# First attention: diagonal score tiles copied out by ScalarE and masked by GpSimd instead of by a matmul

## The diff under test

The score matmul of a diagonal tile starts its bank by itself. ScalarE copies the bank to one of three new tiles `D` in SBUF, which frees the bank; GpSimd masks the copy; VectorE reduces the copy when it comes to the last tile (`kt == 0`) of the same row of tiles. On ScalarE the copies of the tiles of one step stand behind that step's exponential, on GpSimd the masks stand ahead of the next step's cut. The mask tiles and their set-up go, and `QX` now lies in `xh`. `wait_free` replaces the waits on `m_free`, since banks are now freed by two engines.

```diff
+        def diagonal(x):
+            return x[0] == "max" and x[2] == x[3]
+        order = sorted(place, key=place.get)
+        taken_by = [sum(diagonal(x) for x in order[:m + 1]) for m in range(len(order))]
+        def wait_free(eng, m):
+            if diagonal(order[m]):
+                eng.wait_ge(d_full, taken_by[m])
+            else:
+                eng.wait_ge(m_free, m + 1 - taken_by[m])
...
-            QX = [sb(f"QX{i}", [P, S], f32r) for i in range(2)]
+            QX = [xh[:, i * S:(i + 1) * S] for i in range(2)]
+            D = [sb(f"D{i}", [P, HG, P], f32) for i in range(ND)]      # ND = 3
...
@@ tensor: bank
-                        if qt == kt:
-                            nc.tensor.matmul(o, mask4[:, 1, 0:P], mask4[:, 0, :], start=True, stop=False)
                         ins = nc.tensor.matmul(o.rearrange("p (i k) -> p i k", k=P), QB[G % 3][:, qt * P:(qt + 1) * P],
-                                               KZ[G % 3][:, :, kt * P:(kt + 1) * P], start=qt != kt, stop=True)
+                                               KZ[G % 3][:, :, kt * P:(kt + 1) * P], start=True, stop=True)
...
@@ scalar
+                def keep_diagonals(t):
+                    for x in by_step[t]:
+                        if diagonal(x):
+                            n = taken_by[place[x]] - 1
+                            act.wait_ge(m_ready, place[x] + 1)
+                            if n >= ND:
+                                act.wait_ge(d_free, n - ND + 1)
+                            nc.scalar.activation(D[n % ND][:, :, :], PS[:, place[x] % TB, :].rearrange("p (i k) -> p i k", k=P),
+                                                 ACT.Copy).then_inc(d_full, 1)
+                keep_diagonals(-1)
...
                 for t in range(TOTAL):
+                    if t:
+                        keep_diagonals(t - 1)
...
@@ gpsimd
+                def mask_diagonals(t):
+                    for x in by_step[t]:
+                        if diagonal(x):
+                            n = taken_by[place[x]] - 1
+                            d_ = D[n % ND][:, :, :]
+                            pool.wait_ge(d_full, n + 1)
+                            nc.gpsimd.affine_select(out=d_, in_=d_, compare_op=ALU.is_ge, fill=MASKED, base=0,
+                                                    pattern=[[0, HG], [-1, P]], channel_multiplier=1).then_inc(d_cut, 1)
+                mask_diagonals(-1)
                 for t in range(TOTAL):
+                    if t:
+                        mask_diagonals(t - 1)
...
@@ vector: take
+                        if not diagonal(x):
+                            nc.vector.tensor_reduce(NMP[G % 2][:, :, qt, kt:kt + 1], o4, AX.X, ALU.max,
+                                                    negate=True).then_inc(m_free, 1)
+                        if kt == 0:
+                            n = taken_by[place["max", G, qt, qt]]
+                            dve.wait_ge(d_cut, n)
+                            nc.vector.tensor_reduce(NMP[G % 2][:, :, qt, qt:qt + 1], D[(n - 1) % ND][:, :, :], AX.X, ALU.max,
+                                                    negate=True).then_inc(d_free, 1)
```

More of the change, by code:

```diff
@@ L284 @@
 NPB = 12
+ND = 3
 TB = 3
@@ L325, in attention_a @@
         Wo = sb("Wo", [P, P], f32)
-        mask = sb("mask", [P, P], f32)
-        mask4 = sb("mask4", [P, 2, C], f32r)
         w_ld, tab_ld, wo_ld, one_ld, split, v_ready, filled, dve_filled, act_filled, qk_done = (
@@ L381, in _ @@
                         nc.gpsimd.memset(NMP[i][:, :, :, :], BIG).then_inc(filled, 1)
[L382 to L385, removed]
                     pool.wait_ge(w_ld, 16)
@@ L389, in _ @@
                     nc.gpsimd.tensor_tensor(Wl[:, :, :], W[:, :, :], Wh[:, :, :], ALU.subtract).then_inc(split, 1)
[L390 to L393, removed]
             def clear_queries(dve):
@@ L543, in attention_a @@
             R = [sb(f"R{i}", [P, 4, HG], f32) for i in range(4)]
-            m_ready, m_free, nm_ready, s_ready, p_ready, cut, pv_done, ot_ready, r_ready = (
-                sem(n) for n in ("m_ready", "m_free", "nm_ready", "s_ready", "p_ready", "cut", "pv_done",
+            m_ready, m_free, d_full, d_cut, d_free, nm_ready, s_ready, p_ready, cut, pv_done, ot_ready, r_ready = (
+                sem(n) for n in ("m_ready", "m_free", "d_full", "d_cut", "d_free", "nm_ready", "s_ready", "p_ready", "cut", "pv_done",
                                  "ot_ready", "r_ready"))
@@ L567, in _ @@
                     sp.wait_ge(s_ready, STEPS * (G - 2))
-                    sp.wait_ge(m_free, place["turn", G - 3, 1] + 1)
+                    wait_free(sp, place["turn", G - 3, 1])
                     load_group(sp, G)
@@ L577, in bank @@
                     if m >= TB:
-                        pe.wait_ge(m_free, m - TB + 1)
+                        wait_free(pe, m - TB)
                     if x[0] == "max":
@@ L582, in bank @@
                             pe.wait_ge(kq_ld[G % 3], 128 * (G // 3 + 1))
-                        if qt == kt:
-                            nc.tensor.matmul(o, mask4[:, 1, 0:P], mask4[:, 0, :], start=True, stop=False)
                         ins = nc.tensor.matmul(o.rearrange("p (i k) -> p i k", k=P), QB[G % 3][:, qt * P:(qt + 1) * P],
-                                               KZ[G % 3][:, :, kt * P:(kt + 1) * P], start=qt != kt, stop=True)
+                                               KZ[G % 3][:, :, kt * P:(kt + 1) * P], start=True, stop=True)
                     elif x[0] == "add":
                         _, b, h = x
-                        pe.wait_ge(m_free, place["row", b, h] + 1)
+                        wait_free(pe, place["row", b, h])
                         for a in range(4):
@@ L599, in bank @@
                         if x[0] == "row":
-                            pe.wait_ge(m_free, place["out", (G + 1) * GB - 1, h] + 1)
+                            wait_free(pe, place["out", (G + 1) * GB - 1, h])
                         for a in range(4):
@@ L611, in scores @@
                     if kt == 0 and pair == 0:
-                        pe.wait_ge(m_free, place["turn", G, g] + 1)
+                        wait_free(pe, place["turn", G, g])
                     if t >= 2:
@@ L637, in values @@
                     ins.then_inc(pv_done, 1)
-                pe.wait_ge(filled, 11)
+                pe.wait_ge(filled, 7)
                 pe.wait_ge(one_ld, 192)
@@ L664, in output @@
                     if G >= 2:
-                        act.wait_ge(m_free, place["out", G - 2, g] + 1)
+                        wait_free(act, place["out", G - 2, g])
                     nc.scalar.activation(OT[G % 2][:, g * C:(g + 1) * C], PS[:, 7, :], ACT.Copy).then_inc(ot_ready, 1)
+                def keep_diagonals(t):
[8 more added lines that the diff above has]
+                keep_diagonals(-1)
                 act.wait_ge(qk_st[0], 96)
@@ L701, in take @@
                     o4 = o.rearrange("p (a q) -> p a q", q=P)
-                    dve.wait_ge(m_ready, m + 1)
+                    if not diagonal(x):
+                        dve.wait_ge(m_ready, m + 1)
                     if x[0] == "max":
                         _, G, qt, kt = x
-                        nc.vector.tensor_reduce(NMP[G % 2][:, :, qt, kt:kt + 1], o4, AX.X, ALU.max,
-                                                negate=True).then_inc(m_free, 1)
+                        if not diagonal(x):
+                            nc.vector.tensor_reduce(NMP[G % 2][:, :, qt, kt:kt + 1], o4, AX.X, ALU.max,
[5 more added lines that the diff above has]
+                                                    negate=True).then_inc(d_free, 1)
                         if qt % 4 == 3 and kt == 0:
-                            dve.wait_ge(m_free, m + 1)
+                            wait_free(dve, m)
+                            dve.wait_ge(d_free, n)
                             half = slice(qt - 3, qt + 1)
@@ L737, in take @@
                         nc.vector.tensor_tensor(xs, xs, o, ALU.add).then_inc(m_free, 1)
-                dve.wait_ge(filled, 11)
+                dve.wait_ge(filled, 7)
                 for t in range(-1, TOTAL + 1):
```

## What the kernel has to compute

```python
q = _rope(proj(W_q))          # 16 heads of 8
k = _rope(proj(W_k))
v = proj(W_v)
scores = jnp.einsum('bhsd,bhtd->bhst', q, k) * ATTN_SCALE
causal = jnp.triu(jnp.ones((s, s), dtype=bool), k=1)
scores = jnp.where(causal, -jnp.inf, scores)
probs = jax.nn.softmax(scores, axis=-1)
out = jnp.einsum('bhst,bhtd->bhsd', probs, v)
...
x = x + out @ W_o
```

## Baseline

| | |
|---|---|
| median of 3 runs | 1635.86 us |
| profiled execution, its time | 1635.32 us |
| its span | 1633.3 us |
| TensorE busy, whole span | 1504.4 us (92%) |
| VectorE | 1360.1 us (83%) |
| ScalarE | 995.3 us (61%) |
| GpSimd | 478.7 us (29%) |
| in 220 to 260 us: TensorE, VectorE, ScalarE, GpSimd busy | 36.61, 29.08, 21.53, 6.50 us of 40 |

### Profiler output for the unedited kernel

How to read it: one execution, slowest core, us unless ns; L and a number is a source line. 1 busy time by engine, 2 the same in 40 slices (tenths; PEclk the granted TensorE clock), 3 DMA queues, 4 the chain that set the end, 5 groups by cost and what they waited for, 6 DMA issues and landing times. The chain is left out here.

```text
span 1633.3 us, 26215 instructions
## 1 busy us (share of the span) xinstructions
PE 1504.4 (92%) x8322; PEld 1198.5 (73%) x8322; DVE 1360.1 (83%) x2228; ACT 995.3 (61%) x1704; POOL 478.7 (29%) x458
## 2 busy tenths in 40 slices
PE   5699999959999669999999999999999999789997
PEld 4355565537888548888888888888888888667786
DVE  7777677646888739999999999999999999768786
ACT  5256555644555257777777777776777778444453
POOL 4111111220354233332233322333223330012452
PEclk9899999978999779999999999999999999979999
DMA  4500000020540293223442234422344223112400
GB/s 133 168 20 20 20 20 20 1 98 6 117 87 1 111 287 83 53 55 77 90 90 51 51 77 90 90 51 51 77 90 90 54 52 75 34 64 75 118 17 26
DMA packets 82672, 113.93 MB, mean 70 GB/s; under 512 B 6960, under 2 KB 61232, under 8 KB 82480
## 3 DMA queue, kind: packets, MB, share of 16 engines
q1 hardware_dynamic: 82128, 111.55, 27.4%
q0 software_dynamic: 480, 1.57, 0.5%
HBM read 46.86 MB, written 15.86 MB: 38 GB/s over the span
## 5 line engine op out<-in xcount | busy, mean ns | idle before, releaser
L253 ACT ACTIVATE ab_PTh<-PS 128x512 fp32r<-128x512 f32 x512 | 278.7, 596 | 208.4 <-PE PS L207 208.4
L259 DVE TENSOR_TENSOR ab_PTl<-PS,ab_PTh 128x512 fp32r<-128x512 f32 x512 | 329.4, 685 | 29.6 <-ACT ab_PTh L253 19.3
L233 DVE TENSOR_REDUCE ab_nmax<-PS 128x1 f32<-128x1024 f32 x256 | 311.1, 1215 | 14.1 <-PE PS L195 14.1
L239 ACT ACTIVATE ab_probs<-PS,ab_nmax 128x1024 f32<-128x1024 f32 x256 | 286.6, 1120 | 0.0
L207 PE MATMUL PS<-ident,ab_probs 128*128 128x128 f32 x2048 | 266.6, 273 | 0.1
L207 PEld LDWEIGHTS PS<-ident,ab_probs 128*128 128x128 f32 x2048 | 237.6, 141 | 27.9 <-issue 1.1
L193 PE MATMUL PS<-ab_K,ab_QS 128*128 128x512 f32 x512 | 223.6, 437 | 14.0 <-PEq L1170 11.7
L705 DVE TENSOR_REDUCE pa_NMP<-PS 128x4 f32<-128x512 f32 x288 | 176.4, 684 | 52.0 <-PE PS L585 51.2
L195 PE MATMUL PS<-ab_K,ab_QS 128*128 128x512 f32 x512 | 202.1, 395 | 0.0
L224 PE MATMUL PS<-ab_PTl,ab_V 128*128 128x512 f32 x512 | 201.8, 394 | 0.0
L224 PE MATMUL PS<-ab_PTh,ab_V 128*128 128x512 f32 x512 | 200.4, 391 | 0.8 <-ACT ab_OT L269 0.8
(11 more groups left out here) (199 smaller groups left out, 2627.1 us busy)
## 6 DMA issues: line engine op xcount, KB each, us to landing
e_cw<-cw SPq DMA_DIRECT2D x16, 1024.0 KB, 24.7
ab_K<-ab_rh SPq DMA_DIRECT2D x62, 256.0 KB, 5.1
ab_K<-ab_T SPq DMA_DIRECT2D x62, 256.0 KB, 5.1
ab_VS<-v_b SPq DMA_DIRECT2D x16, 512.0 KB, 4.1
ab_QS<-ab_rh SPq DMA_DIRECT2D x31, 256.0 KB, 2.9
ab_QS<-ab_T SPq DMA_DIRECT2D x31, 256.0 KB, 3.7
e_W<-in_f_w SPq DMA_DIRECT2D x20, 384.0 KB, 6.6
v_b<-ab_OT SPq DMA_DIRECT2D x8, 512.0 KB, 4.1
```

The costliest lines, as they stand in the source:

```text
L233: nc.vector.tensor_reduce(nmax[:, k % 4:k % 4 + 1], src, AX.X, ALU.max, negate=True).then_inc(A.max_ready, 1)
L239: nc.scalar.activation(prob[k % 2][:, 0:w], flat(bank(k))[:, 0:w], ACT.Exp, bias=nmax[:, k % 4:k % 4 + 1], scale=1.0, **kw).then_inc(A.p_r ...
L253: nc.scalar.activation(part(k, PTh, a, b), src(m, a, b), ACT.Copy).then_inc(A.ph_ready, 1)
L259: nc.vector.tensor_tensor(part(k, PTl, a, b), src(m, a, b), part(k, PTh, a, b), ALU.subtract).then_inc(A.pl_ready, 1)
```

## Forecast, written ahead of the run

It took VectorE to bind where a group's maxima begin and ScalarE in full-width stretches. Terms -6 + 10 + 9 - 3 = +10, less some 4 us absorbed, gave about +6: 1642 us, range 1623 to 1657.

## On the chip

The kernel now needs 1.5% more time.

The changed kernel takes 1659.13 us (median of 4 runs, 1654.65 to 1666.52), against 1634.9 us for the kernel before on the same chip: 1.0152 times as long, 95% interval 1.0114 to 1.019. It is 24 us slower.

A forecast was written before the change was run, and what follows sets the result against it.

The forecast's parts named there:

- VectorE as the tight engine where a group's maxima begin: First attention, start of a group's maxima: VectorE binds, its reductions about 0.62 us apart nearly without a gap.
- the 10 us for ScalarE's copies: Copies among full-width exponentials, two to three a group, each delay the next scores: 2 x 0.6 us x 8 groups.
- the other terms (-6, +9, -3): Mask matmuls removed, -6 us; VectorE's wait for the first query tile, +9; SBUF reads and shorter set-up, -3.
- The wait for the first tile: First query tile of each group: VectorE waits for ScalarE's copy and GpSimd's mask, 1.2 us a group, 9 us in all.
- less 4: Idle time behind the bursts of value matmuls absorbs some 4 us of the summed +10 us.
- The 3 us that I had placed behind each burst: ScalarE in the first attention: it idles for 3 us behind each burst of value matmuls.
- The gain: 64 mask matmuls removed from TensorE: 15 us at most, counted as 6 us because VectorE or ScalarE often binds.
- the way I gave for a faster kernel: Freed banks and three spare tiles let TensorE run ahead through VectorE's tight stretches: about 1624 us; faster had chance 0.30.
- Set-up and reads from SBUF: VectorE's reductions reading from SBUF and the shorter set-up may return 3 us.

## Review

### Why the prediction was wrong

**Main cause.** The change makes VectorE wait at the start of each group's maxima, where it has no time to spare, and TensorE then runs slower behind the late maxima. The first diagonal tile must pass ScalarE (behind two exponentials) and GpSimd before it can be reduced. That is a wait of 1.77 us in six of the eight groups, and the row maxima are complete 1.70 us later. TensorE stands idle before them for 2.20 us instead of 1.24, and then runs the turn of the maxima and the burst of value matmuls at a mean granted clock of 0.63, 1.64 us longer. Both together make 3.34 of the 3.35 us by which one stretch grew, the *narrow stretch*: the time between two of ScalarE's copies of finished attention output in which the next group's maxima begin. It went from 11.79 to 15.14 us, and over six groups that is 20 of the 24 us. With the first four diagonal tiles of each group put back on the old path the kernel took 1.0011 of the time before, against 1.0152 with the whole change, and the stretch was 11.8 us again.

The wait and the idle time are two effects. With the first diagonal tile alone put back, the kernel took 1.0067 of the time before and VectorE's wait there was 0.27 us, but TensorE's idle time stayed at 2.2 us and the burst was slow in three of six groups; with the first four put back it was 1.25 us. The trace suggests why: VectorE's last reduction before the final one now reads a copy, behind the last bank's, while TensorE has no more work. No run changed that order alone, so this part is not shown.

**Slower, and where.** I forecast slower, 1642 us with a range to 1657; it was 1659.13. VectorE as the tight engine where a group's maxima begin was right. The direction was right in part by luck: without the 10 us for ScalarE's copies, which were not found, the other terms (-6, +9, -3) came to nothing.

**The wait for the first tile: right in place, a little small.** I put 1.2 us a group, 9 us in all (8 x 1.2 is 9.6), on VectorE's wait for the copy and the mask. It delayed the first reduction by 1.65 us in six groups. GpSimd's mask of 512 columns took 634 ns where I had 0.8 us, and from the start of the copy to the reduction it was 1.40 us. The rest is the copy's place on ScalarE: it began 0.37 us after VectorE was ready, because two exponentials stood ahead of it.

**The clock: missing.** This is the step that failed. The sum had no term for TensorE running slower. The stage before ran at a granted clock of 1.00 from 60 to 340 us, and I took every duration of TensorE from it as fixed. The burst went from 2.36 to 3.71 us. With nine needless matmuls placed in the idle time ahead of it, it took 2.36 us again, and four of six narrow stretches fell from 15.12 to 13.43 us. At 1.69 us a group over six groups, this is 10 us that the sum did not have.

**ScalarE's copies: 10 us forecast, less 4, and not found as such.** I argued that copies among full-width exponentials each delay the next scores. The kernel before with 64 such copies added, 39.5 us of ScalarE's time, took 1.0005 of its time. Its *wide stretch*, the one between output copies that holds the full-width exponentials, grew by 0.1 us, from 22.2 to 22.3. Behind the eight full-width exponentials ScalarE waits for scores, 3.79 us before and 3.27 us with the copies, so they took time that was idle. The 3 us that I had placed behind each burst are ScalarE's wait for the burst itself, 3.17 us ahead of one output copy and 1.7 ahead of the other, and the copies did not shorten it. Copies may not be free in every setting, as the next term suggests.

**The gain: 6 us forecast, 5.4 alone, none in the change.** Taking the mask matmuls out and nothing else gave 0.9967, so counting starts of matmuls (0.23 us), with a share for the places where TensorE does not bind, came near. Their busy time (442 ns) would not: 64 of them showed 28.3 us busy and were worth 5.4. The Trainium skill, Perfetto Trace Analysis, opening note, calls matmul busy time a bad metric of how close a kernel is to its limit, because matmuls are pipelined; the trace agrees. In the changed kernel the wide stretch is 22.3 us, not the 21.7 of the run without mask matmuls, so the gain does not appear there. It was 22.3 us in the run with added copies too, and the changed kernel's TensorE waits 6.5 us in all for banks that ScalarE has still to copy. So the copies probably use the gain up, some 0.6 us for each wide stretch; no run shows it alone. This also answers the way I gave for a faster kernel, TensorE running ahead through banks that ScalarE frees: TensorE is done sooner relative to the maxima, and only waits longer for them. (With all of the 15 us back that kernel would have taken 1621 us or less, not the 1624 that I put.)

**Set-up and reads from SBUF: 3 us forecast, not seen.** The reduction takes 679 ns from SBUF and 685 from PSUM, and reductions in a row start 0.60 us apart from either (I had 0.62). The first output copy comes 4.4 us later, not earlier. With the first four tiles put back it is 0.8 us late, so most of that comes with those tiles too; how it divides into waits and clock was not taken apart.

### What to carry to other kernels

Moving work to an idler engine is priced by the first consumer's wait, not by the engine's busy time: 39.5 us of copies that nothing waited for cost nothing measurable, and one wait of 1.77 us in each of six groups did. Before a result takes a longer way, look for an instruction that uses it at once; give those tiles the short way, or put other work between. Where another engine's idle time grows ahead of TensorE's burst, price the burst at the lower clock as well.

### What the runs showed of the hardware

TensorE's clock fell after idle gaps of 2.2 us (granted 0.63 over 201.0 to 205.6 us), while gaps of 1.24 us did not bring it down in the kernel before. The gap does not decide it alone: with the first tile on the old path, 2.18 us of idle time was followed by a burst of 3.94 us in one group and 2.19 us by one of 2.36 us in another. Nor are long gaps needed. Ahead of the last burst of the stage TensorE is idle three times, 0.5, 0.2 and 0.3 us, in the kernel before and in the one with four tiles put back alike; the burst took 2.36 us at a granted clock of 1.00 (340.2 to 342.7 us) in the first and 4.03 us at 0.58 (342.2 to 346.3 us) in the second. With needless matmuls in the gap of 2.2 us the burst ran at full clock in all six groups, and the kernel was no slower for them.

Masking 512 columns on GpSimd took 634 ns where 256 took 406, so the second half cost 0.23 us.
